# Padding the compressed probabilities to 72 rows on TensorE, and normalising the local ones on ScalarE instead of GpSimd

**Profiler page.** One profiled execution on the slowest core, in us unless ns is written; L12 is line 12 of the kernel. 1 busy time (PEld: TensorE's weight loads), 2 busy tenths in 40 slices (PEclk: granted clock), 3 DMA queues, 4 the chain that ended last, 5 costly groups with the idle time before them and its releaser, 6 DMA issues. The chain is left out here.

```text
span 1362.0 us, 24286 instructions
## 1 busy us (share of the span) xinstructions
PE 1217.3 (89%) x7526; PEld 1032.1 (76%) x7526; DVE 1024.4 (75%) x2451; ACT 849.3 (62%) x3068; POOL 614.7 (45%) x435
## 2 busy tenths in 40 slices
PE   4469999999999999999999999997789967899990
PEld 2258888888888888888888888886467856799890
DVE  5857878888788888878888777884986537876663
ACT  1337888887888888788888777884323324444440
POOL 4524434444443444434344343442107746866661
PEclk7779999999999999999999999998699988899995
DMA  7134101111110111111100000000105455677768
GB/s 228 32 137 149 37 26 37 28 35 29 34 38 26 37 28 35 33 29 38 28 15 3 1 1 1 1 0 8 71 1 180 155 176 146 122 120 120 114 108 262
DMA packets 79454, 90.96 MB, mean 67 GB/s; under 512 B 14177, under 2 KB 73826, under 8 KB 78946
## 3 DMA queue, kind: packets, MB, share of 16 engines
q1 hardware_dynamic: 61650, 66.64, 16.1%
q0 software_dynamic: 14448, 19.31, 8.5%
q10 hardware_dynamic: 3232, 3.46, 0.8%
HBM read 65.89 MB, written 40.66 MB: 78 GB/s over the span
## 5 line engine op out<-in xcount | busy, mean ns | idle before, releaser
L1033 POOL TENSOR_TENSOR prob<-prob,inv 128x1024 f32<-128x1024 f32 x64 | 137.9, 2154 | 287.2 <-DVE inv L900 287.2
L789 ACT ACTIVATE prob<-psum,nmx,rstd_q 128x256 f32<-128x256 f32 (+16 forms) x512 | 242.5, 513 | 0.0
L651 PE MATMUL psum<-w_split,h_now 128*128 128x512 f32 x384 | 159.4, 415 | 8.3 <-DVE h_now L955 7.7
L1037 POOL TENSOR_TENSOR rstd<-ms_eps,half_const 128x4 f32<-128x4 f32 x64 | 88.5, 1383 | 163.3 <-DVE ms_eps L868 163.3
L1514 POOL DMA_INDIRECT acc<-y_out,xs_t x79 | 122.7, 1553 | 73.9 <-DVE y_out L1749 68.0
L769 ACT ACTIVATE squares<-qk_tok 128x128 f32<-128x128 f32 x512 | 152.1, 304 | 5.0 <-DVE qk_tok L861 4.3
L652 PE MATMUL psum<-w_split,h_now 128*128 128x512 f32 x384 | 153.5, 400 | 0.0
L653 PE MATMUL psum<-w_split,h_now 128*128 128x512 f32 x384 | 153.2, 399 | 0.0
L702 PEld LDWEIGHTS psum<-probT,v_ring 128*128 128x128 f32 x1024 | 120.3, 193 | 18.3 <-ACT probT L804 18.1
L702 PE MATMUL psum<-probT,v_ring 128*128 128x128 f32 x1024 | 130.2, 281 | 0.0
L789 ACT ACTIVATION_READ_ACCUMULATOR prob<-psum,nmx,rstd_q 128x1 f32 x512 | 117.9, 230 | 0.0
(11 more groups left out here) (278 smaller groups left out, 3689.0 us busy)
## 6 DMA issues: line engine op xcount, KB each, us to landing
xs<-in_pads SPq DMA_DIRECT2D x45, 273.0 KB, 3.3
xs_t<-xs SPq DMA_DIRECT2D x79, 136.5 KB, 2.7
x_acc<-in_w_ex SPq DMA_DIRECT2D x9, 608.0 KB, 4.0
w_stage<-in_w_groups SPq DMA_DIRECT2D x48, 96.0 KB, 1.9
acc<-in_pads SPq DMA_DIRECT2D x2, 2176.0 KB, 13.7
stage<-in_w_ex SPq DMA_DIRECT2D x7, 608.0 KB, 4.8
sh_raw<-in_w_sh SPq DMA_DIRECT2D x1, 2304.0 KB, 9.3
x_acc<-in_x SPq DMA_DIRECT2D x2, 1024.0 KB, 14.6
```

The lines of the kernel that those rows point to most:

```text
L651: t.matmul(out, lhs[1], rhs[0], start=start, stop=False)
L789: ins = a.activation(prob[:, h, lo:hi], psum[:, SC_BANK + h, lo:hi], ACT.Exp, bias=nmx[:, c, h:h + 1], scale=rstd_q[:, h:h + 1], accum_out ...
L1033: g.tensor_tensor(prob[:, :, at], prob[:, :, at], bc(inv[:, 0, :], 2, 2 * P), ALU.mult).then_inc(s["prob_ready"], 1)
L1037: g.tensor_tensor(rstd[:, 0, :], ms_eps[:, 0, :], half_const[:, 0:HG], ALU.pow).then_inc(s["rstd_ready"], 1)
```

**Timings so far.**

- median of 3 runs: 1360.64 us (1355.6 to 1361.33)
- profiled execution: 1363.89 us, span 1362.0 us
- TensorE matmul busy: 1217.3 us (89%)
- TensorE weight load busy: 1032.1 us (76%)
- VectorE busy: 1024.4 us (75%)
- ScalarE busy: 849.3 us (62%)
- GpSimd busy: 614.7 us (45%)

**Task.**

```python
attn = softmax(concat([where(cmask, q @ ck.T * scale, -1e9), sink_s]))   # compressed entries, one per 16 tokens
ctx_c = attn[..., :C] @ cv + attn[..., C:] * sink_v
lattn = softmax(where(lmask, q @ lk.T * scale, -1e9))                    # local: 0 <= d <= 128
ctx_l = lattn @ lv
merged = 0.5 * (ctx_c + ctx_l)
out = merged @ Wo + bo
```

**Change tried.** The compressed probabilities are turned, copied and multiplied with at least KC = 72 rows, whatever the tile; the columns beyond a tile's own are set to zero once per group by VectorE. The local probabilities are multiplied with their inverse sums by four ScalarE activations of 128x256, ahead of ScalarE's splitting of weights, and no longer by one GpSimd operation of 128x1024.

```diff
+KC = P // 2 + P // R
...
+            def rows_of(u):
+
+                return max(width(u), KC)
...
                         for c in parts:
-                            lo, n = (LC, width(u)) if c == 2 else (c * P, P)
+                            lo, n = (LC, rows_of(u)) if c == 2 else (c * P, P)
                             for h in range(HG):
                                 ins = t.transpose(psum[0:n, t_banks[c], h * P:(h + 1) * P], prob[:, h, lo:lo + n], ident[:])
...
                         if nxt2:
                             pe.wait_ge(s["v_out"], u + 3)
-                        n = width(u)
+                        n = rows_of(u)
                         ent = [probT_ent[0:n, part, :, :].rearrange("p h t -> p (h t)") for part in range(2)]
                         t.matmul(psum[:, V_BANK, :], cv_split[0:n, 0, :], ent[0], start=True, stop=True)
...
+                    def normalise(u):
+
+                        act.wait_ge(s["inv_ready"], u + 1)
+                        for h in range(HG):
+                            ins = a.activation(prob[:, h, 0:2 * P], prob[:, h, 0:2 * P], ACT.Identity, scale=inv[:, 0, h:h + 1])
+                        ins.then_inc(s["prob_ready"], 1)
...
                             act.wait_ge(s["p_turned"], 3 * u + n + 1)
-                            n = width(u) if c == 2 else P
+                            n = rows_of(u) if c == 2 else P
                             to = probT_ent[0:n, 0, :, :] if c == 2 else probT[:, c, :, :]
...
                         keep_rstd(u)
+                        if prev:
+                            normalise(u - 1)
                         if weights:
                             split_weights(u + 1)
...
                         dve.wait_ge(s["exps_done"], u + 1)
+                        if tile_of(u) == 0:
+                            v.memset(prob[:, :, LC + width(u):LC + KC], 0.0)
                         v.reciprocal(inv[:], sums[:]).then_inc(s["inv_ready"], 1)
...
                         dve.wait_ge(s["p_ready"], 3 * u + 1)
-                        n = width(u)
+                        n = rows_of(u)
                         v.tensor_tensor(probT_ent[0:n, 1, :, :].rearrange("p h t -> p (h t)"), psum[0:n, T_BANK, :],
...
-                    def normalise(u):
-                        pool.wait_ge(s["inv_ready"], u + 1)
-                        at = slice(0, 2 * P)
-                        g.tensor_tensor(prob[:, :, at], prob[:, :, at], bc(inv[:, 0, :], 2, 2 * P), ALU.mult).then_inc(s["prob_ready"], 1)
...
                     def step(u, prev=True, nxt=True, nxt2=True, weights=True, outs=True):
-                        if prev:
-                            normalise(u - 1)
```

More of the change, by code:

```diff
@@ L851, in _ @@
                     run_steps(step)
+                    normalise(NU - 1)
                     probs_evac(NU - 1)
@@ L1056, in _ @@
                     run_steps(step)
-                    normalise(NU - 1)
         att.close()
```

**Predicted.** It took TensorE as practically always busy in the attention, in a loop with ScalarE. Narrow steps gain 13 us, wide steps with weights lose 3 us: 10 us less, 1351 us, between 1338 and 1368 us.

**After the run.** The edit saved 1.2% of the run time.

The median went from 1358.12 us to 1340.93 us; the ratio is 0.988, with a 95% interval of 0.984 to 0.993. The medians alone give 0.987. The profiled execution after took 1339.76 us.

The account below looks back on a forecast made before the run.

Parts of the forecast that it names:

- The pause: Attention steps of tiles 0 to 7: TensorE pauses around matmuls of few rows; 0.55 us each, at most 17.6 us.
- ScalarE's cost in steps of few rows: Steps of tiles 0 to 7: four new ScalarE operations and waiting, 1.35 us, lengthen the step by about 0.14 us.
- ScalarE's slack: Attention step: ScalarE's idle time before the value and probability copies, together 1.21 us, absorbs most of its new work.
- Steps of many rows: The 24 wide attention steps with weights to split: each loses up to 0.14 us, 3 us in all.
- giving GpSimd slack: Attention steps: GpSimd's multiplication leaves the path, but had slack there; no gain was counted for it.
- The last group: Last 16 attention steps, without weights to split: ScalarE's new work adds nothing to the step.
- The sum: All attention steps: 32 narrow ones gain 13 us, 24 wide ones lose 3 us, 10 us less in all.
- The other side: Attention: ScalarE's operations do not overlap, cost 0.44 us more, set nearly every step; about 1372 us; chance of slower 0.18.

**Why the prediction was right, and where it missed.**

The main cause: in the 32 steps of tiles 0 to 7, matmuls of at most 64 rows stood between matmuls of 128, and TensorE lost time at the crossings. With 72 rows it does not. The change took 16.6 us off the attention, 15.0 us of it in these steps. With the padding alone the kernel took 1342.18 us against 1359.64 us (ratio 0.985, interval 0.983 to 0.988). With ScalarE's part alone it took 1359.21 us (ratio 1.000, interval 0.998 to 1.002), and with everything but 64 rows in place of 72 it took 1360.26 us in one run.

TensorE's weight loads in the table of waits show it in the kernel before (us in total, times, longest):

```profile
PEld psum L659 <- POOL qk_rot L1040: 12.5, 25, 3.2
...
PEld psum L659 <- issue: 8.0, 33, 0.2
...
PEld psum L697 <- issue: 5.3, 32, 0.2
```

The load of the first compressed values (L697) waited 32 times for nothing that the profile shows, and 32 is the number of steps with at most 64 rows. The loads for turning queries and keys (L659), which follow the last of these matmuls, waited 33 times in the same way. From the first load of the compressed values to the loads for turning it was 3.07 us with 64 rows and, with the padding alone in a step of the last group, 2.49 us with 72. The Trainium skill has a rule for this, in "TensorEngine Tiling (Array Packing)", section "Key Properties": "Changing tiling mode (not just tile) drains the TensorE", where the modes listed by that page include halves of 64 rows. The runs agree with it in both respects that they can show, an edge between 64 and 72 rows (steps of 13.42 us and 12.95 us) and idle time on going in (0.17 us a step) and on going out (0.24 us); that the matmuls before did run in such a mode is inferred.

Point by point:

- **The pause.** The prediction took 0.55 us per step from two timelines, and read it as TensorE pausing. With the padding alone the gain was 0.54 us per step in the first three groups and 0.70 us in the last. In the first three groups part of it was not to be had that way: with the pause gone, TensorE came so early that it waited for the keys which GpSimd scales, 0.23 us in one step and 50 times in all (25 times before). The wait in the kernel with the padding alone:

  ```profile
  PEld psum L664 <- POOL qk_rot L1047: 19.0, 50, 3.3
  ```

  The 0.55 us was also short of the whole pause, since it ended with ScalarE's copy of the context. The crossing behind the last matmul of few rows, some 0.24 us idle, delays only TensorE's next work and lay outside the 0.55 us; with the padding alone it was gained in the last group and turned into that wait for the keys in the others. All crossings together come to about 0.75 us: the 0.17 us ahead of the first load and the 0.58 us between 3.07 us and 2.49 us.
- **ScalarE's cost in steps of few rows.** Predicted 0.14 us. The full change measured 12.95 us per step against 12.80 us with the padding alone, so 0.16 us, and 12.62 against 12.64 us in the last group, so nothing. That the total was right is luck, as two errors cancelled: an operation takes 0.50 us, not 0.41 us, and from the start of the four to the next operation 1.61 us pass, not 1.24 us. The slack was larger too, by 0.36 us, as the next point says. The copy of h, from which 0.41 us was taken, has no scale read from memory. The Trainium skill, "ScalarE: Activation LUTs", section "What ACT_TABLE_LOAD costs", states that each pointer operand of [128,1] adds about 93 ns. The 0.498 us against 0.41 us agree with it.
- **ScalarE's slack.** The prediction summed idle times, 0.52, 0.23 and 0.46 us. Where an operation starts without a wait it overlaps its neighbour by about 0.1 us (0.09 us at the value copy after the change), and behind a wait it does not, so a wait costs its idle time and the lost overlap. From start to start the three gaps shrank by 0.61 us (0.76 to 0.15 us, to the value copy), 0.38 us (1.86 to 1.48 us, from the copy of h to the first probability copy) and 0.58 us (1.05 to 0.47 us, between the probability copies): 1.57 us, not 1.21 us.
- **Steps of many rows: this step failed.** Predicted was a loss of up to 0.14 us in 24 steps, 3 us. Tiles 8 to 14 gained 0.10 us in each of 21 steps, 2.1 us. Besides reading ScalarE's slack too small, the prediction was wrong for these steps in giving GpSimd slack: TensorE waited in 25 steps for the keys that GpSimd scales, 12.5 us before (3.2 us of it once) and 3.5 us, in one wait, after. The keys came late since VectorE's split of weights, ahead of them in its program, took 0.92 us in the steps with weights, and takes 0.36 us with GpSimd's multiplication gone. With ScalarE's part alone these steps took 13.05 us, and with the padding alone 13.15 us, so the gain here is that of the moved multiplication. Only the three steps of tile 15 lost, 0.48 us each (12.39 to 12.86 us). Nearly half of that is a term which the prediction left out: VectorE's zeroing of the extra columns, 0.27 us ahead of the reciprocals of the next tile 0. With the padding alone the steps of tile 15 lost 0.21 us, with ScalarE's part alone 0.24 us.
- **The last group.** The prediction said that ScalarE would cost nothing in the last 16 steps, and then charged all 32 steps of few rows with it. The eight steps of tiles 0 to 7 there gained 0.72 us each, not 0.41 us: 5.7 us instead of 3.3 us.
- **The sum.** 13 us were predicted from the steps of few rows, and 15.0 us measured; minus 3 us from the others, and plus 0.9 us measured (2.1 + 0.2 - 1.4). The first and last steps gave 0.7 us more. Together that makes 16.6 us where 10 us were predicted.
- **The other side**, a ScalarE program that sets every step, was half right: it does set the steps after the change. With 0.46 us of ScalarE work added to each step of the kernel after, the steps of the first three groups grew by 0.44 us. The four operations did overlap, but cost 0.37 us more than the prediction's sum, close to the 0.44 us of this other side. The slack, 0.36 us larger than read, made up for it: most steps now take 12.9 to 13.2 us, less than the 13.1 to 13.5 us before.

Where the work of normalising is done turned out to be of no use by itself: with the padding the kernel took 0.985 of the time before with GpSimd normalising, and 0.988 with ScalarE, and the two intervals overlap (0.983 to 0.988 and 0.984 to 0.993). The medians are 1342.18 us and 1340.93 us.

**What to carry to other kernels.**

Where a matmul of at most 64 rows stands between matmuls of 128, try it with more than 64 rows and zeros in the rest: here 72 rows in place of 8 to 64, at no more columns, took away 0.5 to 0.7 us per step. In the timeline such a place shows as idle time of the weight load that the profile puts down to nothing. That mark alone is no proof: after the change the first load of the compressed values still shows 14.9 us of such idle time, in 37 waits, and it grew to 39.7 us when ScalarE got 0.46 us more to do per step, so there it is ScalarE that comes late. When work is moved to an engine, count the slack there from start to start instead of summing idle times, price the operation by a row with the same kinds of operands, and look for what the engine that is relieved was holding up.

**What was not expected of the hardware.**

The edge is sharp: 64 rows cost what 8 to 64 rows cost (with ScalarE normalising, steps of 13.42 us, and 13.43 us without any padding when two slow steps at the very start are left out), and 72 rows give 12.95 us. And GpSimd's multiplication of 2.15 us held up a VectorE operation with both inputs in SBUF, 0.92 us instead of 0.36 us, while the one before it, which reads PSUM, took 1.22 us before and after. The Trainium skill, "SBUF — State Buffer", section "Who interferes with whom", says that a VectorE instruction with two SBUF inputs contends with a GpSimd instruction that reads SBUF; these rows agree.
